# The third layer's weighted incidence: built in the first layer's edge loop, stored as fp32, and read by both convolutions of a four-layer graph network

**Trace summary.** The page is one execution under the profiler, slowest core; times in us unless marked ns, Lnnn a source line. Parts: engine busy times, 40 slices in busy tenths (PEclk is TensorE's granted clock), DMA queues, the critical chain, the costliest instruction groups (busy, mean ns, idle before and its releaser), DMA issues. The chain is left out here.

```text
span 7612.0 us, 169418 instructions
## 1 busy us (share of the span) xinstructions
PE 6107.2 (80%) x44804; PEld 4625.2 (61%) x44804; DVE 4982.1 (65%) x18456; ACT 1838.4 (24%) x5490; POOL 4762.0 (63%) x4919
## 2 busy tenths in 40 slices
PE   5888888888868888888888778887688887476676
PEld 3777777777745566556565556565366564365464
DVE  6666666666655666666665488887688886544444
ACT  2000000000013334445552233332233332100100
POOL 1777777777717777777777555676166673363462
PEclk9555555555558999999999889999799999688788
DMA  2444444344323444444453311111011111465574
GB/s 76 108 109 108 108 108 108 108 108 108 108 64 100 108 107 113 120 121 142 152 159 99 70 26 21 24 26 23 21 22 23 25 27 29 144 233 187 178 248 137
DMA packets 456485, 743.63 MB, mean 98 GB/s; under 512 B 226224, under 2 KB 260398, under 8 KB 451764
## 3 DMA queue, kind: packets, MB, share of 16 engines
q0 software_dynamic: 182016, 276.61, 16.5%
q1 hardware_dynamic: 262330, 370.90, 15.4%
q10 hardware_dynamic: 11808, 92.33, 3.0%
HBM read 624.33 MB, written 111.84 MB: 97 GB/s over the span
## 5 line engine op out<-in xcount | busy, mean ns | idle before, releaser
L572 POOL DMA_INDIRECT node_arrays<-tab,gather_ids x4376 | 4224.4, 965 | 1679.5 <-issue 1443.1
L1668 PE MATMUL bank<-node_arrays 128*128 128x147 f32 (+4 forms) x3776 | 1071.3, 401 | 211.3 <-DVE node_arrays L1715 191.4
L1668 PEld LDWEIGHTS bank<-node_arrays 128*128 128x128 f32 x3776 | 615.9, 199 | 574.4 <-DVE node_arrays L1715 398.4
L1643 ACT COPY node_arrays<-bank 128x147 f32<-128x147 f32 (+4 forms) x1888 | 639.5, 358 | 860.6 <-PE bank L1668 845.1
L843 PE MATMUL bank<-node_arrays 64*128 64x64 f32 x3136 | 771.1, 424 | 16.5 <-DVE node_arrays L869 16.3
L1715 DVE TENSOR_SCALAR node_arrays<-iota_free,near_tile_columns 128x147 f32<-128x147 f32 (+4 forms) x1888 | 779.2, 413 | 0.7
L854 PE MATMUL bank<-onehot,node_arrays 128*128 128x64 f32 x3136 | 772.4, 428 | 0.0
L1358 PEld LDWEIGHTS bank<-identity,node_arrays 128*80 128x80 f32 x3136 | 388.6, 161 | 577.5 <-DMA node_arrays<-tab,gather_ids 496.9
L843 PEld LDWEIGHTS bank<-node_arrays 64*128 64x128 f32 x3136 | 697.5, 325 | 62.8 <-DVE node_arrays L869 16.8
L572 POOL DMA_INDIRECT edge_weights<-tab,gather_ids x512 | 483.0, 943 | 374.9 <-issue 286.7
L854 PEld LDWEIGHTS bank<-onehot,node_arrays 128*128 128x128 f32 x3136 | 698.5, 328 | 26.2
(11 more groups left out here) (261 smaller groups left out, 9264.5 us busy)
## 6 DMA issues: line engine op xcount, KB each, us to landing
node_arrays<-in_dst_rows SPq DMA_DIRECT2D x784, 128.0 KB, 3.0
node_arrays<-tab,gather_ids POOLq DMA_INDIRECT x4376
node_arrays<-inc SPq DMA_DIRECT2D x28, 1400.0 KB
node_arrays<-inc SPq DMA_DIRECT2D x28, 1344.0 KB
node_arrays<-inc SPq DMA_DIRECT2D x16, 1800.0 KB
inc<-node_arrays ACTq DMA_DIRECT2D x16, 1764.0 KB
node_arrays<-inc SPq DMA_DIRECT2D x16, 1728.0 KB
node_arrays<-in_ea_T SPq DMA_DIRECT2D x392, 64.0 KB
```

The source lines that it names most:

```text
L572: nc.gpsimd.indirect_dma_start(rows[:, u * J + j, :], None, table, bass.IndirectOffsetOnAxis(ap=m.idx[:, u, j:j + 1], axis=0)).then_inc(ga ...
L1643: kept.inc(nc.scalar.copy(buf.inc(d)[:, :, k * win:(k + 1) * win], inc_banks[d.mod(j, 4)][:, 0:width].rearrange("p (t c) -> p t c", c=win)))
L1668: made.inc(nc.tensor.matmul(inc_banks[new.mod(j, 4)][:, 0:width], buf.row1[:, b, :], buf.mark[:, b, 0:width], start=True, stop=True))
```

**Timings so far.**

| what | value |
|---|---|
| median of 3 runs | 7622.08 us (7609.73 to 7639.22) |
| profiled execution | 7613.77 us, span 7612.0 us |
| PE, DVE, POOL busy share of the span | 80%, 65%, 63% |
| ACT busy share | 24% |
| DMA | 743.63 MB, mean 98 GB/s |

**Reference program.**

```python
h = relu(layernorm(x))                       # before each layer
# layer 0 (in code: l0), one pass over the edges
k   = sigmoid(relu(concat(h[dst], h[src]) @ cw1 + cb1) @ cw2 + cb2)
agg = segment_sum(k * sin(phases[src] - phases[dst]), dst)
# layer 1 (l1), one pass over the edges
msg = gelu(gelu(concat(h[src], h[dst], edge_attr) @ W_m1 + b_m1) @ W_m2 + b_m2)
# layer 2 (l2), two convolutions, l2e0 and l2e1
deg = segment_sum(edge_weight, dst) + 1
msg = rsqrt(deg)[src] * edge_weight * rsqrt(deg)[dst] * (h @ W)[src];  agg = segment_sum(msg, dst)
# layer 3 (l3), two convolutions, l3e0 and l3e1
msg = (h[src] @ W1 + h[src] * h[dst] @ W2) * rsqrt(deg_out[src] * deg_in[dst])
```

**Patch.** Each group of the first layer's edge loop gives three tiles (1176 in all) whose weighted incidence is now built in that loop. DVE writes a low-bits one-hot scaled by three bf16 parts of the weight for the first of the three tiles (L1041), plain low-bits one-hots for the other two (L1044) and the marks (L1047). ACT scales the other two tiles' one-hots, three parts each (L972), and now also the four one-hots of the gate (L966, before L880 on DVE). PE multiplies three parts per tile (L1006). ACT copies the product from PSUM (L952) and stores a unit of six tiles in DRAM as fp32 (L956). The gate's product is in bf16 with the table in three parts (L998, before L843). In layer 2 `weighted_sums` takes the place of `sum_sources`: SP reads a batch of 24 tiles (28 batches) or 12 tiles (42 batches), PE multiplies its 49 chunks (L1796), and DVE adds tile by tile (L1840). The stored columns are 296352 fp32 numbers on each of 128 partitions, 151.7 MB, written once and read twice. The 98 groups that are not covered (392 gathers a convolution) go as before, with the one-hot written and multiplied by the weight in two instructions (L1820, L1825). Each convolution of layer 2 also gets a `leftover_sums` loop. The source digits and places that layer 2's node work computed are computed once, in l0n (class `WeightedColumns`, nine steps between the chunks). In layer 3's `stored_sums` the places are read 16 at a time instead of 8, before the waits.

The core of the diff:

```diff
-    for turns, dense, win in ((6, 8, 3), (3, 6, 4), (3, 5, 5), (7, 4, 6), (3, 3, 7)):
...
+    for turns, win, per in ((14, 3, 2), (8, 4, 2), (6, 5, 2), (8, 6, 4), (4, 7, 4), (9, 8, 4)):
...
+                def keep_tiles(g):
+                    s, b = g.stretch, g.u // 2
+                    if g.u % 2 == 0 and (not isinstance(g.i, int) or g.turn >= 1):
+                        act.wait_ge(stored[b], 16 * g.turn)
+                    whole = unit[:, b, 0:s.unit].rearrange("p (t c) -> p t c", t=NT)
+                    for j in range(PER_GROUP):
+                        k = (g.u % 2) * PER_GROUP + j
+                        made.done(act, tile(g, j))
+                        kept.inc(nc.scalar.copy(whole[:, :, k * s.win:(k + 1) * s.win],
+                                                build_banks[j][:, 0:s.width].rearrange("p (t c) -> p t c", c=s.win)))
+                    if g.u % 2:
+                        kept.done(act, tile(g, PER_GROUP - 1))
+                        act.dma_start(dr["inc2"][:, ds((g.turn - 2 * s.turn0) * (2 * s.unit) + (s.at0 + b * s.unit), s.unit)],
+                                      unit[:, b, 0:s.unit]).then_inc(stored[b], 16)
...
+                    if g := at(2):
+                        k_set.done(act, g.g)
+                        plain.done(act, g.g)
+                        for j in range(J):
+                            last = nc.scalar.activation(m.onehot[:, g.b, j, :], oh1[:, g.b, j, :], ACT.Copy,
+                                                        scale=m.kgate[:, g.b, j:j + 1])
+                        ok_set.inc(last)
+                        marked.done(act, g.g)
+                        for j in range(1, PER_GROUP):
+                            for k in range(3):
+                                last = nc.scalar.activation(scaled[g.b][:, j, k, :], m.lo1[:, g.b, j, :], ACT.Copy,
+                                                            scale=near_w[:, g.half, g.u * PER_GROUP + j, k:k + 1])
+                        parts.inc(last)
...
-                            last = nc.tensor.matmul(z[:, j * D:(j + 1) * D], ot[:, g.b, j * P:(j + 1) * P],
-                                                    win[:, g.b, :], start=True, stop=True)
+                            for k in range(3):
+                                last = nc.tensor.matmul(z[:, j * D:(j + 1) * D], ot[:, g.b, j * P:(j + 1) * P],
+                                                        win[:, g.b, k * D:(k + 1) * D], start=(k == 0), stop=(k == 2))
                         z_set.inc(last)
+                    if g := at(3):
+                        parts.done(pe, g.g)
+                        for j in range(PER_GROUP):
+                            kept.done(pe, tile(g, j), PER_GROUP)
+                            for k in range(3):
+                                last = nc.tensor.matmul(build_banks[j][:, 0:g.stretch.width], scaled[g.b][:, j, k, :],
+                                                        mark[:, g.b, j, 0:g.stretch.width], start=(k == 0), stop=(k == 2))
+                            made.inc(last)
...
+                        added.done(pe, g.g, 2)
+                        for j in range(J):
+                            nc.tensor.matmul(m.ps[2 + g.b][0:4, WIN:2 * WIN],
+                                             m.dw[:, g.tiles(j, 1), :].rearrange("p a k -> p (a k)"),
+                                             oh1[:, g.b, j, :], start=(j == 0), stop=(j == J - 1))
...
+                def marks(g):
+                    s, mine = g.stretch, near[:, g.half]
+                    made.done(v, tile(g, PER_GROUP - 1), 2 * PER_GROUP)
+                    if g.u == 0:
+                        tiles = ds(g.turn * n12, n12)
+                        nc.vector.tensor_copy(mine[:, 0, :], columns.kept_lo[:, tiles])
+                        nc.vector.tensor_copy(mine[:, 1, :], columns.kept_combo[:, tiles])
+                        nc.vector.tensor_copy(near_w[:, g.half], m.dw[:, tiles, 0:3]).then_inc(near_set, 1)
+                        v.wait_ge(near_set, g.turn + 1)
+                    first = g.u * PER_GROUP
+                    lo, combo = (mine[:, k, first:first + PER_GROUP] for k in range(2))
+                    nc.vector.scalar_tensor_tensor(
+                        out=scaled[g.b][:, 0], in0=bc(ids.unsqueeze(1), [P, 3, P]), scalar=lo[:, 0:1],
+                        in1=bc(near_w[:, g.half, first, :].unsqueeze(2), [P, 3, P]), op0=ALU.is_equal, op1=ALU.mult)
+                    nc.vector.tensor_tensor(m.lo1[:, g.b, 1:PER_GROUP, :], bc(ids.unsqueeze(1), [P, PER_GROUP - 1, P]),
+                                            bc(lo[:, 1:PER_GROUP].unsqueeze(2), [P, PER_GROUP - 1, P]), ALU.is_equal)
+                    for j in range(PER_GROUP):
+                        last = nc.vector.tensor_scalar(mark[:, g.b, j, 0:s.width], m.iota16[:, 0:s.width],
+                                                       combo[:, j:j + 1], None, ALU.is_equal)
+                    marked.inc(last)
...
-                        near_columns(nc, m, v, g, ok_set, near, m.dstrel[:].rearrange("p g j -> p (g j)"))
-                        nc.vector.tensor_tensor(oh1[:, g.b], bc(ids.unsqueeze(1), [P, J, WIN]),
-                                                bc(m.near[:, 0, g.u * J:(g.u + 1) * J].unsqueeze(2), [P, J, WIN]),
-                                                ALU.is_equal)
-                        for j in range(J):
-                            at_j = g.u * J + j
-                            last = nc.vector.tensor_scalar(m.onehot[:, g.b, j, :], ids,
-                                                           m.near[:, 0, at_j:at_j + 1], m.kgate[:, g.b, j:j + 1],
-                                                           ALU.is_equal, ALU.mult)
-                        ok_set.inc(last)
+                        plain.inc(nc.vector.tensor_tensor(
+                            oh1[:, g.b], bc(ids[:, 0:WIN].unsqueeze(1), [P, J, WIN]),
+                            bc(m.dstrel[:, ds(g.g, 1), :].rearrange("p a j -> p (a j)").unsqueeze(2), [P, J, WIN]),
+                            ALU.is_equal))
+                        marks(g)
...
+def weighted_sums(nc, m, dr, name):
...
+                used.done(sp, n.b, 2)
+                sp.dma_start(incidence(n), dr["inc2"][:, ds(n.n * size + s.at0, size)]).then_inc(landed[n.h], 16)
...
+                if older:
+                    summed.done(pe, older.b)
+                for t in range(NT):
+                    half = slice(0, D) if t % 2 == 0 else slice(D, P)
+                    out = m.ps[2 + n.h][half, 0:s.cols].rearrange("p (a c) -> p a c", a=units)
+                    last = nc.tensor.matmul(out, buf.table[:, t, :], inc[:, :, t, :], start=(t < 2), stop=(t >= NT - 2))
+                used.inc(last)
...
+                        nc.vector.tensor_tensor(
+                            m.onehot[:, g.b], bc(ids.unsqueeze(1), [P, J, WIN]),
+                            bc(buf.late[:, ds(g.q, 1), :].rearrange("p a j -> p (a j)").unsqueeze(2), [P, J, WIN]),
+                            ALU.is_equal).then_inc(plain, 1)
+                        v.wait_ge(plain, g.q + 1)
+                        oh.inc(nc.vector.tensor_tensor(m.onehot[:, g.b], m.onehot[:, g.b],
+                                                       bc(m.ew[:, g.tiles()].unsqueeze(2), [P, J, WIN]), ALU.mult))
+                if not old:
+                    return
+                win, last = old.step.win, old.step.batch - 1
+                summed.done(v, old.b, 1)
+                places = window_bases(nc, v, m.tile_i, old.tile(0), 12)
+                v.sem_clear(chain)
+                used.done(v, old.b)
+                for k in range(last + 1):
+                    if k and k % 12 == 0:
+                        places = window_bases(nc, v, m.tile_i, old.tile(k), 12)
+                    if k:
+                        v.wait_ge(chain, k)
+                    at = ds(places[k % 12], win)
+                    nc.vector.tensor_tensor(m.E[:, at], m.E[:, at], m.ps[2 + old.h][:, k * win:(k + 1) * win],
+                                            ALU.add).then_inc(chain, 1)
+                v.wait_ge(chain, last + 1)
+                bases = window_bases(nc, v, m.base_i, old.groups[0].q + WEIGHTED_LATE, len(old.groups))
+                for g, base in zip(old.groups, bases):
+                    seg.done(v, g.q)
+                    late_added.done(v, g.q, 1)
+                    add = nc.vector.tensor_tensor(m.E[0:D, ds(base, WIN)], m.E[0:D, ds(base, WIN)],
+                                                  m.ps[4 + g.b][0:D, 0:WIN], ALU.add)
+                    late_added.inc(add)
+                late_added.done(v, old.groups[-1].q)
...
+                places = window_bases(nc, v, m.tile_i, old.window(0), 16)
```

More of the change, by code:

```diff
@@ new lines, with __init__, tile @@
+class WeightedBuffers:
+    def __init__(self, m):
+        self.inc, = m.carve(m.AD, [(P, 2, WEIGHTED_BATCH)])
+        n = NG - WEIGHTED_LATE
```

(16 more changed lines are left out.)

700 lines of the change are left out of this document (342 added, 358 removed).

**Outcome.** Run time went down by 6.2%.

| kernel | median | fastest to slowest | ratio to before, 95% interval |
|---|---|---|---|
| before | 7630.65 us (4 runs, beside these) | 7609.73 to 7647.14 | |
| changed | 7157.74 us (4 runs) | 7141.97 to 7161.04 | 0.9378 [0.9362, 0.9395] |

The change takes 6.2% off; the forecast was 7190 us, 0.5% too high. The profiled execution has a span of 7157.2 us against 7612.0, 454.8 less.

What follows compares the result with a forecast made beforehand. POOL's gathers bound l0e, DVE mainly layer 2. From 7613.8 us: +110 for l0e, +20 for l0n, -602 for layer 2, +38 for leftover loops gave 7180, as a median 7190 us; range 7040 to 7460.

Steps and rivals of the forecast that it cites:

- The bound of l0e: First layer's edge loop: POOL's 1568 gathers set the pace; the added DVE, ACT and PE work is hidden.
- The term +110 of l0e: First layer's edge loop grows to 2080 us: 70 for longer gathers, 40 for waits; bounds 0 and +410.
- The mechanism behind the longer gathers: l0e: DVE's two-port modes lock POOL's descriptor writing out of the shared port; fp16 marks as in l1e, 45 ns a gather.
- The clock: PE in l0e: low clock, 1.2 GHz, at win 3, costing nothing or little; high clock from the wider steps on.
- 3.08 + 0.37 win: PE's time in us for an l0e group at 1.2 GHz, low price: 4.2 at win 3, 6.0 at win 8.
- its first rival: PE sets l0e, clock staying at 1.2 GHz: +290 in place of +110, 7370 us; chance 0.17 for PE or ACT.
- Node stages at nothing: Node stages such as l1n and l2n0 were forecast to change by 0 us.
- Layer 2, -285 and -279: l2e0 and l2e1 with their leftover loops: 670 us each, -304 and -298, and 19 us for each leftover loop.
- the ring: Layer 2, 12 tiles at win 8: two-buffer load and product take 6.7 us a batch, DVE 6.8; 22 us added.
- DVE idle little: Sign that the forecast is right: each l2e near 670 us, DVE's L1840 additions at 0.305 us, DVE rarely idle.
- 620 us a convolution with the smallest l0e: Layer 2's lower bound per convolution together with l0e's smallest growth, given as the low end, 7040 us, of the range.
- the slower rival: PE's weight loads at the low clock aren't hidden: l0e 3030 us, +1060, total 8130 us; chance 0.05.

Runs made afterwards that it cites:

- e3: Changed kernel with only the first of the weight's three bf16 parts in the stored incidence, three products a group instead of nine: l0e 2015 us.
- e9: Changed kernel with each of the nine products that build the incidence in l0e issued twice: l0e 2021 us.
- e2: Changed kernel with each unit of the incidence stored a second time, to a tensor of its own: l0e 2019 us.
- e1: Changed kernel with l0e's marks reading fp32 column numbers instead of fp16 in the steps with win 3 to 5: l0e 2029 us.
- e5: Changed kernel with l0e's marks reading the column numbers from PSUM instead of SBUF: 7123.64 us, 0.9365 of before; l0e 1999 us.
- e4: Changed kernel with layer 2's late groups' products added before a batch's tiles, not behind them: 7126.52 us, 0.935 of before.
- e8: Changed kernel with marks from PSUM in l0e and l1e, late groups first and loads in two pieces in layer 2: 7051.96 us, 0.9274 of before.
- e7: Changed kernel with each layer 2 batch's incidence loaded in two pieces, each buffer freed after its products: 7095.21 us, 0.932 of before.

**Why the prediction was right, and where its terms were off.**

**The bound of l0e.** Right. Nothing but the length of the gathers moved it: a third of the products (e3), double products (e9) and double stores (e2) left 2015 to 2021 us, fp32 marks (e1) added 9, and marks that read PSUM (e5) took 20 off.

**The term +110 of l0e was mis-sized; it measured +47.** I took l1e's 45 ns for every gather, 70 us. It was 17 ns at win 3 and 49 at win 8, 24 on average, 38 us: the marks of l1e are 343 to 490 columns wide and these begin at 147. The other 40 us, for waits between fuller engines, were 9. ACT came to 4.0 us a group (4.1 forecast), DVE to 3.8 (4.2).

**The mechanism behind the longer gathers.** Its direction was right, but I spoke of fp16 marks; e1 refutes that part, e5 shows that reading the marks' input from SBUF is what counts. The Trainium skill (SBUF — State Buffer, section "SBUF: two separate sides") names an fp32 copy from SBUF to SBUF as one that takes the shared port pair; the 985 ns with fp32 marks at win 4 and 5 and the 954 to 959 there with PSUM as source agree in direction. The fp16 marks lengthen gathers too (994 ns at win 8).

**The clock.** I expected the low clock at win 3 and the high one from the wider steps on. At win 3 and 4 PE was at 1.2 GHz. At win 5 the table has 0.72, but part of that stretch is without records; e4, whose L1019 takes the same 406 ns there, has 0.55. At win 6 to 8 it was granted 0.73 to 0.83. So it rose less and later than I said, and it did not matter. The low ends of my prices held: 469/112 = 4.2 us a group at win 3 and 291/64 = 4.55 at win 4, as 3.08 + 0.37 win gives. The timeline of a group at win 3 shows why:

```profile
401.30 0.82 PE L998 MATMUL bank<-node_arrays 64*128 64x64 bf16 x12
402.42 1.29 PE L1006 MATMUL bank<-node_arrays 128*128 128x147 bf16 x9 [0.30 <-ACT node_arrays L952]
403.64 0.37 PE L1013 MATMUL bank<-node_arrays 128*4 128x64 bf16 x4
```

The twelve small products take 0.82 us with the length of the last one in it (0.24) and start 53 ns apart, so they cost 0.05 us each and not the 0.107 by which the prediction priced a weight load in its first rival.

**Node stages at nothing.** l1n and l2n0 took 9 us more each, without a change in their work. In l1n of the changed kernel and of e4:

```profile
L1272 PE MATMUL bank<-w_w_m,node_arrays 64*128 64x160 f32 x98 | 24.4, 440 | 0.4 <-ACT node_arrays L438 0.4
```

```profile
L1272 PE MATMUL bank<-w_w_m,node_arrays 64*128 64x160 f32 x98 | 15.2, 306 | 0.4 <-ACT node_arrays L438 0.4
```

The same products at a clock of 0.54 and of 0.68: l1n is 77 to 78 us in the changed kernel and in e8, and 68 to 69 before and in all other runs. Code and work of l1n are the same in all of them, so these 9 us belong to the execution and not to the change. l2n0 is 54 us before, in e5 and in e7, and 61 to 63 in the other runs. l1e, without PSUM marks of its own, varies from 2043 to 2062 us between the runs, so its +8 is within that too. What sets the clock at the entry of l1n stays open.

**Layer 2, -285 and -279, measured -264 and -270.** DVE's chain sets the batches of 24 and of 12 up to win 6, as I said, but a read of twelve places is 0.96 us and not 0.65, and I had overlooked that the late product waits for DVE and DVE for it (0.5 us a batch, e4). At win 8 I had called the ring as long as DVE's work and added 22 us; it was 1.0 to 1.2 us a batch longer, since from a load's issue to its product 10 to 11 us passed and not 8.3, and e7 shows that splitting the loads gives it back. "DVE idle little" was a poor sign: an addition of 0.16 us stands for 0.30 us of the chain, so DVE shows 41% busy where it sets the pace.

**The sum.** The errors of +63 in l0e and +7 in l0n (too high) stood against 30 in layer 2 and 26 in l1n, l1e and l2n0 (too low), with 9 of layer 3 on the first side; that only 21 us were left is partly luck. Two sums of the prediction are off in themselves: 620 us a convolution with the smallest l0e gives 7190 - 110 - 100 = 6980 as the lower end and not 7040, and the slower rival's +1060 in place of +110 gives 8140 and not 8130.

**What to carry to other kernels.**

Work that is needed twice was cheap in a loop whose pace another queue sets. There the thing to price is not only the engines' load but what the new instructions do to that queue: here, where their input comes from (SBUF or PSUM). When two conditions look equally long in a two-buffer ring (load plus product against the consumer's chain), price the load by its wait and not by its best rate: here the ring lost, and loads in pieces with a release for each piece gave it back. Shortening the instructions of a queue helps only where the queue sets the pace: 13 ns a gather gave 20 us in l0e, 46 ns gave 3 in l1e. And a median that falls by 62 us does not say that the edit took 62 off: the loops that it touches have to show it.

**What the runs showed of the hardware.**

PE's granted clock was higher when more products were given to it in the same time (0.73 at win 3 in e9, where the change ran at 1.2 GHz), and the busy time fell (448 against 469 us), so that 27% more instructions (4614 for 3645) took no more time. A granted clock of 1.00 in the table alone isn't evidence, since it also stands for missing records; the duration of a known product is (428 ns at 1.2 GHz for a 64-column fp32 one).

Beside DVE marks whose input is in SBUF a gather on POOL took 962 ns (147 columns) to 994 ns (392 columns), against 945 before, and 985 ns with fp32 marks at win 4 and 5. With the input in PSUM a mark takes twice as long itself (609 against 318 ns at 392 columns), and the gathers take 953 to 961 ns.
